# Graph network on one core: six of 32 columns of a convolution iteration from the table on chip, not four

## The chip, the cores and the metric

The kernel runs on one core of a Trainium2 chip. The metric is device time in microseconds of one execution; the lower the better. The kernel before takes 14742.57 us, the median of three runs (14740.69 to 14744.67).

The engines of the core are named as the profile names them: PE (TensorE, matrix products), DVE (VectorE), ACT (ScalarE), POOL (GpSimd, which here only issues indirect DMAs), SP (SyncE, which issues the plain DMAs). PEld is the weight loading of PE.

## The reference

Four graph layers run one after the other on the same graph of 6250 nodes (64 features) and 200,000 edges; edges are sorted by `dst`. Each takes `h = relu(layernorm(x))` and adds its result to `x`. The change is in the first of them, three rounds of a convolution:

```python
def hgcn_forward(x, W, b, edge_weight, edge_row, edge_col):
    h = proj(expmap0(x, c), c)
    for i in range(L):                                  # L = 3
        mv = proj(mobius_matvec(W[i], h, c), c)
        h = proj(mobius_add(mv, hyp_bias, c), c)
        ht = logmap0(h, c)
        msgs = edge_weight[:, None] * ht[edge_col]      # gather a row per edge
        agg = segment_sum(msgs, edge_row, N_NODES)      # sum them per node
        h = proj(expmap0(agg, c), c)
        ht = relu(logmap0(h, c))
        h = proj(expmap0(ht, c), c)
    return h
```

The other three layers are two attention layers and one message network; each also gathers one row per edge and sums over the edges of a node.

## The kernel before, in words

Edges are first sorted on the device into buckets of 128 nodes (49 node tiles), padded so that a group of 256 edges (two columns of 128) belongs to one node tile. There are 832 groups. A pass over all groups is a loop of 52 iterations (`ITER`), each with 16 steps (`BODY`); a step handles one group, so an iteration has 32 columns. The first step group is written out ahead of the loop, and what lags behind is written out after it (`steps`). There are six passes: three convolutions (`GCN`), attention, message network, attention.

In a convolution pass the work of a step `u` is spread over the engines, which meet at semaphores only; each engine runs its own list in order.

- POOL (`gathers`, L441) fetches the table rows of a column with one indirect DMA from `table` in memory into the ring `G`, which holds the 32 columns of one iteration. Column pair `q` may be refilled when the sum of its last group is done (`agg_ready`). SP loads the indices for it, half an iteration at a time (L394), and waits for the gathers that used them.
- In a convolution the last two of 16 steps are not gathered (`fetched(n)` is 14): their four columns come from a copy of the table on chip, split in three bf16 parts (`table_parts`). DVE takes the row numbers of these columns (`choose`, at step 10), PE spreads them over all partitions (`spread`, at step 13, f32 products with the identity, into `ps_code`), ACT subtracts the partition's own number and writes `code` as bf16 (`codes`, L1353). It waits until all one-hots of the iteration have been made from the old `code`. Then, for each of the 49 tiles, DVE compares `code` with the tile's number (`tile_hots`, L760), which gives a one-hot matrix of 128 x 512, four columns wide, and PE multiplies it with the tile of the table, four products of 192 columns (`rows_from_table`, L1460), summed over the tiles in four accumulators, two to a bank (`ps_rows`). Steps 0 to 11 take four tiles each, step 12 the last one. Eight buffers hold one-hots (`SLOTS`); a tile's may be made when the tile eight before it has been used. At step 13 DVE adds the three parts and writes the rows into `G` (`take_rows`, L769), and PE may begin the next iteration's first tile only after that.
- For each step DVE makes two weighted one-hots of the edges' nodes (`weighted_one_hot`, L721), PE multiplies them with the rows in `G` (`sums`, L1435) into one of two banks (`ps_a`), and DVE adds the result to the node tile's sums (`add_up`, L866). DVE does that one step later (`lag` is 1), after the one-hots of the step; PE waits for the add-up of the group two before (`acc_done`) ahead of each sum.

At the head of each iteration DVE loads the 24 tile numbers of its groups into registers (`tiles_of`, L704). In the first convolution pass it also unpacks two further pieces of the sorted edges there (`unpack`, L1109 to L1121), for 48 of the 52 iterations.

Of the kernel before, what the change touches and what calls it, by code (L numbers as in the profile page):

```python
# [51 lines left out]
ON_CHIP = 4  # L52
SLOTS = 8
TILES_A_STEP = 4
STEPS_N = TP // 4
# [45 lines left out]
def build(nc, d, out):  # L101
    with ExitStack() as ctx:
# [3 lines left out]
        def sem(name):  # L106
# [29 lines left out]
                    for h in range(2)]  # L136
# [80 lines left out]
        code = OHB[:, :, :, :].rearrange("p q s c -> p (q s c)")[:, 0:ON_CHIP * P]  # L217
        tile_rows = [t_.bitcast(BF16) if t_ is v_flat else t_ for t_ in
                     (OHT[:, :, :].rearrange("p r e -> p (r e)"), v_flat)]

        def tile_hot(t):
            at = t % SLOTS // 2 * (ON_CHIP * P)
            return tile_rows[t % 2][:, at:at + ON_CHIP * P]

# [13 lines left out]
        ps_code = bank[4]  # L238
        ps_rows = [bank[2], bank[3], bank[7], bank[0]]
# [37 lines left out]
        tile_ready, tile_used = sem("tile_ready"), sem("tile_used")  # L277
# [174 lines left out]
        def _(v):  # L452
# [255 lines left out]
            def run_pass(n, tregs):  # L708
# [44 lines left out]
                def tile_hots(i, u):  # L753
# [106 lines left out]
                def add_up(g, r, t):  # L860
# [3 lines left out]
                    if kind == GCN:  # L864
                        acc = sums_of[:, bass.ds(t, 1), :].rearrange("p a c -> p (a c)")
                        v.tensor_tensor(acc, acc, ps_a[r % 2][:, 0:D], ALU.add).then_inc(acc_done, 1)  # L866
# [8 lines left out]
                lag = {GCN: 1, ATT: 8, MLP: 7}[kind]  # L875

                def step(u, i, t):
# [50 lines left out]
                    if live(0) and u == 10:  # L928
                        choose(i + 1)
                    if live(0) and u == 13:  # L930
                        take_rows(i)
                    if live(lag):
                        add_up(g - lag, (u - lag) % 8, t[u - lag + LAG])
# [308 lines left out]
        def _(a):  # L1242
# [105 lines left out]
            def codes(n):  # L1348

                def made(i):  # L1350
# [4 lines left out]
                made(0)  # L1355
                with a.Fori(1, ITER + 1) as i:
                    made(i)
# [12 lines left out]
            for layer in range(LAYERS):  # L1370
# [9 lines left out]
                codes(layer)  # L1380
# [13 lines left out]
        def _(pe):  # L1394
# [36 lines left out]
            def sums(g, q, r, n, parts, w):  # L1431

                need(pe, acc_done, g + (n * NG - 1))
                for c in range(2):
                    o = pe.matmul(ps_a[r % 2][:, 0:w], OH[:, q, c, :], parts[c], start=c == 0, stop=c == 1)  # L1435
# [238 lines left out]
```

## Time and profile before

| | |
|---|---|
| median of three runs | 14742.57 us |
| the profiled execution | 14747.3 us |
| its span, first to last instruction | 14745.3 us |
| mean granted clock of TensorE | 0.671 |
| busy: PE, PEld | 9539.8 us (65%), 8557.1 us (58%) |
| busy: DVE, ACT, POOL | 10272.8 us (70%), 3696.0 us (25%), 10593.6 us (72%) |
| POOL, gathers (L441) | 9360 of 969 ns |

```profile
PE   0000007777778888788887888887555555788887
DVE  7870007777776666766667888888766666888888
ACT  1000000000000000000002666665222222666666
POOL 3777777777767777677776777675677776777776
PEclk9985558888888888788887555555555555555555
```

The strips cut the span in 40 slices of 369 us; a digit is the busy share of a slice in tenths, and for PEclk the granted clock. Slices 0 to 5 are the sorting, 6 to 21 the three convolution passes (2222 to about 7930 us), with a clock of 7 to 8 tenths, and the rest the other three passes at 5 tenths. A clock of 1.0 is 2.4 GHz, 0.5 is 1.2 GHz. Engines run side by side, so that no share of busy time is by itself the time that its engine costs.

### The profile page before, as it was taken

The numbers are of one execution on the slowest core, as the hardware profiler recorded it, in microseconds if no ns is written. First come the engines' busy times: TensorE is split into PE (matmuls) and PEld (weight loads), VectorE is DVE, ScalarE is ACT, GpSimd is POOL, SyncE is SP. The second block draws the span as 40 slices with busy tenths as digits, with TensorE's granted clock in tenths as the row PEclk, the third lists the DMA queues.
The fourth block names the chain that finished last, engine by engine and source line by source line (L and its number), as shares of the span: only waits on it lengthen the run. The fifth ranks groups of instructions, "written<-read, shape, count | busy, mean of one in ns | idle before, by whom it ended". The sixth has DMA issues, their size and how long they took to land.

```text
span 14745.3 us, 373775 instructions
## 1 busy us (share of the span) xinstructions
PE 9539.8 (65%) x89162; PEld 8557.1 (58%) x89163; DVE 10272.8 (70%) x48212; ACT 3696.0 (25%) x12116; POOL 10593.6 (72%) x10932
## 2 busy tenths in 40 slices
PE   0000007777778888788887888887555555788887
PEld 0000007777767777677776777776444444777777
DVE  7870007777776666766667888888766666888888
ACT  1000000000000000000002666665222222666666
POOL 3777777777767777677776777675677776777776
PEclk9985558888888888788887555555555555555555
DMA  2111112222211111111111111111111111111111
GB/s 100 26 25 26 26 28 46 41 42 41 37 27 27 27 27 27 27 27 27 27 27 27 27 26 26 26 26 21 28 27 27 27 27 23 32 28 27 27 27 28
DMA packets 499837, 446.20 MB, mean 30 GB/s; under 512 B 291533, under 2 KB 316749, under 8 KB 498254
## 3 DMA queue, kind: packets, MB, share of 16 engines
q0 software_dynamic: 349696, 337.89, 13.9%
q1 hardware_dynamic: 149454, 102.38, 2.5%
q14 instruction: 650, 5.32, 0.1%
q8 instruction: 37, 0.61, 0.0%
HBM read 368.39 MB, written 65.20 MB: 29 GB/s over the span
## 4 chain that ended last, share of the span: by engine, by line
PE 32%; DVE 23%; issue 18%; POOL 13%; DVEq 8%; DMA 5%; ACT 1%; POOLq 0%; ACTq 0%; SPq 0%
PE bank L1460 16%; PE bank L1435 10%; POOL packed L422 10%; DMA G<-table,idx 4%; DVEq L704 3%; POOL G L441 3%; DVE r_gm L778 2%; DVE OH L721 2%; PE bank L1517 2%; DVE OHB L732 2%; PE bank L1529 2%; DVE ACC L872 1%; DVE e_arg L823 1%; PE bank L1448 1%; DVEq L706 1%
## 5 line engine op out<-in xcount | busy, mean ns | idle before, releaser
L441 POOL DMA_INDIRECT G<-table,idx x9360 | 9069.1, 969 | 3429.9 <-issue 2384.3
L1460 PE MATMUL bank<-UZ,OHT 128*128 128x192 bf16 x15600 | 2085.4, 260 | 537.3 <-DVE OHT L760 537.3
L1435 PE MATMUL bank<-G,OH 128*128 128x64 f32 x9984 | 1687.0, 301 | 590.7 <-DVE OH L721 461.4
L422 POOL DMA_INDIRECT packed<-Y,slab_pos x1568 | 1524.3, 972 | 670.8 <-issue 495.0
L1460 PE MATMUL bank<-UZ,V 128*128 128x192 bf16 x14976 | 1993.4, 259 | 0.0
L1435 PEld LDWEIGHTS bank<-G,OH 128*128 128x128 f32 x9984 | 1497.5, 217 | 762.0 <-DVE OH L721 688.3
L1460 PEld LDWEIGHTS bank<-UZ,OHT 128*128 128x128 bf16 x15600 | 1503.6, 111 | 577.9 <-DVE OHT L760 555.8
L1353 ACT ACTIVATE OHB<-bank,const 128x512 bf16<-128x512 f32 x159 | 109.3, 687 | 6711.8 <-PE bank L1448 6711.8
L1435 PE MATMUL bank<-ZR,OH 128*128 128x65 f32 x6656 | 1765.2, 418 | 0.0
L1435 PEld LDWEIGHTS bank<-ZR,OH 128*128 128x128 f32 x6656 | 1623.7, 334 | 0.2
L721 DVE TENSOR_SCALAR OH<-const,DL,W 128x128 f32<-128x128 f32 x4992 | 1566.8, 370 | 0.2 <-issue 0.2
L1529 PE MATMUL bank<-ER,OHT 128*128 x9984 | 995.6, 174 | 733.9 <-DVE negm_lo L807 547.7
L760 DVE TENSOR_SCALAR OHT<-OHB 128x512 bf16<-128x512 bf16 x3900 | 1164.8, 299 | 379.4 <-issue 379.1
L1460 PEld LDWEIGHTS bank<-UZ,V 128*128 128x128 bf16 x14976 | 1405.1, 104 | 17.3
L866 DVE TENSOR_TENSOR ACC<-ACC,bank 128x64 f32 x2496 | 551.1, 221 | 1233.5 <-PE bank L1435 1190.3
L1529 PEld LDWEIGHTS bank<-ER,OHT 128*128 128x128 bf16 x9984 | 782.1, 104 | 1031.4 <-issue 902.4
L760 DVE TENSOR_SCALAR V<-OHB 128x512 bf16<-128x512 bf16 x3744 | 1133.0, 303 | 0.0
L1517 PE MATMUL bank<-const,V 128*128 128x128 f32 x3328 | 1114.6, 439 | 21.9 <-ACT V L1319 21.8
L1448 PE MATMUL bank<-const,chosen 128*128 128x128 f32 x1272 | 219.8, 327 | 1293.6 <-DVE chosen L496 1293.6
L732 DVE TENSOR_TENSOR OHB<-iota_b,DLw 128x256 bf16<-128x256 bf16 x2496 | 1047.5, 420 | 6.2 <-issue 6.2
L1506 PE MATMUL bank<-ident_b,OHB 128*128 128x128 bf16 x4992 | 1009.0, 305 | 40.7 <-DVE OHB L732 40.7
L1448 PEld LDWEIGHTS bank<-const,chosen 128*128 128x128 f32 x1272 | 193.4, 231 | 1294.2 <-DVE chosen L496 1294.2
(281 smaller groups left out, 18436.1 us busy)
## 6 DMA issues: line engine op xcount, KB each, us to landing
G<-table,idx POOLq DMA_INDIRECT x9360, 2.5
packed<-Y SPq DMA_DIRECT2D x42, 640.0 KB, 17.7
UZ<-packed SPq DMA_DIRECT2D x104, 256.0 KB, 2.7
Y<-in_payload SPq DMA_DIRECT2D x98, 256.0 KB
packed<-Y,slab_pos POOLq DMA_INDIRECT x1568
table<-Y SPq DMA_DIRECT2D x6, 1690.0 KB, 5.5
idx<-SRC SPq DMA_DIRECT2D x624, 8.0 KB
X<-in_x SPq DMA_DIRECT2D x1, 1568.0 KB, 8.2
```

The lines of the kernel that those rows point to most:

```text
L422: pool.indirect_dma_start(out=packed_rows, out_offset=bass.IndirectOffsetOnAxis(ap=slab_pos[:, h, c:c + 1], axis=0), in_=slab[:, h, c, :], ...
L441: pool.indirect_dma_start(out=G[:, 2 * q + c, :], out_offset=None, in_=table, in_offset=bass.IndirectOffsetOnAxis(ap=idx[:, h, j:j + 1], a ...
L721: o = v.tensor_scalar(OH[:, q, c, :], iota, DL[:, at], W[:, at], ALU.is_equal, ALU.mult)
L732: v.tensor_tensor(OHB[:, q, :, :], iota_b[:, :].unsqueeze(1).to_broadcast([P, 2, P]), DLw[:, 2 * u:2 * u + 2].unsqueeze(2).to_broadcast([P ...
L760: v.tensor_scalar(tile_hot(tile), code, float(tile), None, ALU.is_equal).then_inc(tile_ready, 1)
L866: v.tensor_tensor(acc, acc, ps_a[r % 2][:, 0:D], ALU.add).then_inc(acc_done, 1)
L1435: o = pe.matmul(ps_a[r % 2][:, 0:w], OH[:, q, c, :], parts[c], start=c == 0, stop=c == 1)
L1448: o = pe.matmul(ps_code[:, c * P:(c + 1) * P], chosen[:, c:c + 1].to_broadcast([P, P]), ident, start=True, stop=True)
L1460: o = pe.matmul(ps_rows[c // 2][:, c % 2 * 3 * D:(c % 2 + 1) * 3 * D], tile_hot(tile)[:, c * P:(c + 1) * P], table_parts[:, tile, :, :].re ...
L1506: o = pe.matmul(ps_m[r % 2][:, c * P:(c + 1) * P], OHB[:, q, c, :], ident_b[:, :], start=True, stop=True)
L1517: o = pe.transpose(ps_x[r % 2][:, c * P:(c + 1) * P], V[:, r % 4, c, :], ident)
L1529: pe.matmul(e[:, c:c + 1], one, ER3[:, bass.ds(t, 1), k], start=k == 0, stop=k == 2)
```

## The change

Six instead of four columns of an iteration come from the table on chip, so the last three of 16 steps are not gathered (`fetched(n)` is 13). A tile's one-hot is 128 x 768 and takes six products; the six accumulators fill three banks, and `take_rows` has three reductions. The codes take two banks, and two activations of ACT.

One tile in three (tiles 2, 5, ..., 47: 16 of 49) gets its one-hot from ACT, as relu(1 - (tile - code)^2) with two activations, the second of which waits for the first (`squared`). PE waits for it on a semaphore of its own (`tile_made`). There are seven buffers for one-hots instead of eight, in other places: `OHT`, `V`, `OHB`, `ZR`; `code` lies in `E8S`.

The sums of the steps go round three banks, and DVE adds them up two steps later instead of one (`GCN_LAG`). PE waits ahead of a sum for the add-up of the last group that used its bank (`sums_behind`). `choose` moves from step 10 to 3, `spread` from step 13 to 6, and it uses transposes in place of f32 products. ACT makes the codes of the next iteration after its own tiles of this one, and waits for all one-hots of the iteration from both engines.

```diff
-ON_CHIP = 4
-SLOTS = 8
+ON_CHIP = 6
+SLOTS = 7
 TILES_A_STEP = 4
+GCN_LAG = 2
+SHARE = 3
...
-        code = OHB[:, :, :, :].rearrange("p q s c -> p (q s c)")[:, 0:ON_CHIP * P]
+        code = E8S[:, :, :].rearrange("p q c -> p (q c)")[:, 0:ON_CHIP * P]
...
+        by_scalar = [t for t in range(T) if SHARE and t % SHARE == SHARE - 1]
+        by_vector = [t for t in range(T) if t not in by_scalar]
...
-        ps_code = bank[4]
-        ps_rows = [bank[2], bank[3], bank[7], bank[0]]
+        ps_code = [bank[4], bank[7]]
+        ps_rows = [bank[2], bank[3]] + ([bank[0]] if ON_CHIP > 4 else [])
+        ps_sums = [bank[5], bank[6], bank[1]]
+        sums_bank = [u % 3 for u in range(BODY - 1)] + [1]
+        sums_behind = [next(k for k in range(1, BODY) if sums_bank[(u - k) % BODY] == b) for u, b in enumerate(sums_bank)]
...
                     for tile in range(u * TILES_A_STEP, min((u + 1) * TILES_A_STEP, T)):
+                        if tile in by_scalar:
+                            continue
                         need(v, tile_used, j + max(tile - SLOTS + 1, 0))
...
-                lag = {GCN: 1, ATT: 8, MLP: 7}[kind]
+                lag = {GCN: GCN_LAG, ATT: 8, MLP: 7}[kind]
...
-                    if live(0) and u == 10:
+                    if live(0) and u == 3:
                         choose(i + 1)
...
-                    need(a, tile_ready, i * T + n * ITER * T)
-                    a.activation(code, ps_code[:, 0:ON_CHIP * P], ACT.Identity, bias=own_row).then_inc(code_ready, 1)
+                    need(a, tile_ready, i * n_v + n * ITER * n_v)
+                    need(a, tile_made, i * n_a + n * ITER * n_a)
+                    for h in range(0, ON_CHIP, 4):
+                        wide = min(ON_CHIP - h, 4) * P
+                        o = a.activation(code[:, h * P:h * P + wide], ps_code[h // 4][:, 0:wide], ACT.Identity, bias=own_row)
+                    o.then_inc(code_ready, 1)
+
+                def tiles(i):
+                    if n_a:
+                        a.wait_ge(code_ready, i + (n * (ITER + 1) + 1))
+                    for k, tile in enumerate(by_scalar):
+                        need(a, tile_used, i * T + (n * ITER * T + max(tile - SLOTS + 1, 0)))
+                        a.activation(tile_hot(tile), code, ACT.Square, scale=-1.0, bias=bins[:, tile:tile + 1]).then_inc(squared, 1)
+                        a.wait_ge(squared, i * n_a + (n * ITER * n_a + k + 1))
+                        a.activation(tile_hot(tile), tile_hot(tile), ACT.Relu, scale=-1.0, bias=ones[:, 0:1]).then_inc(tile_made, 1)
...
+                codes(0)
+                tiles(0)
+                codes(1)
+                with a.Fori(1, ITER) as i:
+                    tiles(i)
+                    codes(i + 1)
...
-            def sums(g, q, r, n, parts, w):
+            def sums(g, q, to, behind, n, parts):
 
-                need(pe, acc_done, g + (n * NG - 1))
+                need(pe, acc_done, g + (n * NG + 1 - behind))
...
-                        o = pe.matmul(ps_code[:, c * P:(c + 1) * P], chosen[:, c:c + 1].to_broadcast([P, P]), ident,
-                                      start=True, stop=True)
+                        o = pe.transpose(ps_code[c // 4][:, c % 4 * P:(c % 4 + 1) * P], chosen[:, c:c + 1].to_broadcast([P, P]), ident)
...
-                        pe.wait_ge(tile_ready, i * T + (n * ITER * T + tile + 1))
+                        if tile in by_scalar:
+                            pe.wait_ge(tile_made, i * len(by_scalar) + (n * ITER * len(by_scalar) + by_scalar.index(tile) + 1))
+                        else:
+                            pe.wait_ge(tile_ready, i * len(by_vector) + (n * ITER * len(by_vector) + by_vector.index(tile) + 1))
...
-                        if u == 13:
+                        if u == 6:
                             spread(i + 1)
```

## Rows read from the trace of the kernel before

**Rows 1.** Windows: stretch, length, busy of PE, PEld, DVE, ACT, POOL; clock, DMA

```profile
5000.00:5500.00 500.00, 407.10 (x3767) 382.17 (x3764) 336.23 (x1407) 9.62 (x14) 380.25 (x394) 0.86 0.17 27
```

**Rows 2.** Groups, second pass, 4500 to 6000: line, count; busy, mean ns; idle before

```profile
L441 POOL DMA_INDIRECT G<-table,idx x1179 | 1142.5, 969 | 359.2 <-issue 320.5 <-PE bank L1435 38.7
...
L760 DVE TENSOR_SCALAR OHT<-OHB 128x512 bf16<-128x512 bf16 x1052 | 312.6, 297 | 107.0 <-issue 107.0
```

**Rows 3.** Timeline of ACT, first and last code, first two passes: start, us, instruction

```profile
2228.54 0.69 ACT L1353 ACTIVATE OHB<-bank,const 128x512 bf16<-128x512 f32 x1 [1194.60 <-PE bank L1448]
...
4089.53 0.69 ACT L1353 ACTIVATE OHB<-bank,const 128x512 bf16<-128x512 f32 x1 [33.80 <-PE bank L1448]
...
4155.00 0.69 ACT L1353 ACTIVATE OHB<-bank,const 128x512 bf16<-128x512 f32 x1 [28.74 <-PE bank L1448]
...
6007.91 0.69 ACT L1353 ACTIVATE OHB<-bank,const 128x512 bf16<-128x512 f32 x1 [36.12 <-PE bank L1448]
```

**Rows 4.** Timeline of PE, one iteration of the second pass

```profile
5004.84 0.49 PE L1460 MATMUL bank<-UZ,OHT 128*128 128x192 bf16 x4
...
5014.68 0.82 PE L1460 MATMUL bank<-UZ,OHT 128*128 128x192 bf16 x4 [1.98 <-DVE OHT L760]
...
5020.17 0.49 PE L1460 MATMUL bank<-UZ,OHT 128*128 128x192 bf16 x4
...
5021.49 0.58 PE L1435 MATMUL bank<-G,OH 128*128 128x64 f32 x4
5021.91 0.49 PE L1460 MATMUL bank<-UZ,OHT 128*128 128x192 bf16 x4
...
5040.60 0.49 PE L1460 MATMUL bank<-UZ,OHT 128*128 128x192 bf16 x4
```

**Rows 5.** Timeline of PE: first pass, both ends; second pass, next restart

```profile
2809.43 0.82 PE L1460 MATMUL bank<-UZ,OHT 128*128 128x192 bf16 x4 [6.57 <-DVE OHT L760]
...
2832.44 0.49 PE L1460 MATMUL bank<-UZ,OHT 128*128 128x192 bf16 x4
...
5050.09 0.82 PE L1460 MATMUL bank<-UZ,OHT 128*128 128x192 bf16 x4 [2.08 <-DVE OHT L760]
...
5053.23 0.49 PE L1460 MATMUL bank<-UZ,OHT 128*128 128x192 bf16 x4
```

**Rows 6.** Timeline of DVE, second pass, the end of an iteration

```profile
5005.85 1.01 DVE L769 TENSOR_REDUCE G<-bank 128x128 f32<-128x384 f32 x2
5007.63 0.22 DVE L866 TENSOR_TENSOR ACC<-ACC,bank 128x64 f32 x1 [0.77 <-PE bank L1435]
5007.81 0.60 DVE L721 TENSOR_SCALAR OH<-const,DL,W 128x128 f32<-128x128 f32 x2
...
5011.50 0.22 DVE L866 TENSOR_TENSOR ACC<-ACC,bank 128x64 f32 x1
5014.28 0.34 DVE L760 TENSOR_SCALAR OHT<-OHB 128x512 bf16<-128x512 bf16 x1 [2.56 <-issue]
```

**Rows 7.** Timeline of DVE, first pass, the end of an iteration

```profile
2837.84 0.21 DVE L866 TENSOR_TENSOR ACC<-ACC,bank 128x64 f32 x1
...
2844.82 0.29 DVE L760 TENSOR_SCALAR OHT<-OHB 128x512 bf16<-128x512 bf16 x1 [2.20 <-issue]
```

**Rows 8.** Windows around that end in the second pass; columns as in 1

```profile
5006.00:5008.00 2.00, 1.15 (x10) 1.18 (x11) 1.24 (x4) 0.00 (x0) 1.44 (x2) 1.00 0.18 27
...
5009.00:5010.00 1.00, 0.59 (x3) 0.62 (x4) 0.00 (x0) 0.24 (x1) 0.71 (x1) 0.50 0.23 33
...
5019.00:5020.00 1.00, 1.00 (x15) 1.00 (x12) 1.00 (x5) 0.00 (x0) 0.69 (x2) 1.00 0.07 13
```

**Rows 9.** Groups of ACT by form, whole span

```profile
L1312 ACT ACTIVATE OH<-OHB,const 128x256 f32<-128x256 bf16 x1664 | 825.0, 496 | 34.5 <-DVE OHB L732 17.8 <-issue 9.9 <-PE bank L1435 6.8
...
L1353 ACT ACTIVATE OHB<-bank,const 128x512 bf16<-128x512 f32 x159 | 109.3, 687 | 6711.8 <-PE bank L1448 6711.8
```

**Rows 10.** Timeline of PE, attention, two transposes

```profile
8199.65 0.67 PE L1517 MATMUL bank<-const,V 128*128 128x128 f32 x2
```

More of the change, by code:

```diff
@@ L216, in build @@
         chosen = sb("chosen", [P, ON_CHIP])
[L217 to L219 removed]
+        code = E8S[:, :, :].rearrange("p q c -> p (q c)")[:, 0:ON_CHIP * P]
+        slot_homes = [(OHT[:, :, :].rearrange("p r e -> p (r e)"), 0), (OHT[:, :, :].rearrange("p r e -> p (r e)"), P * BODY // 2),
+                      (v_flat.bitcast(BF16), 0), (v_flat.bitcast(BF16), P * BODY // 2),
+                      (OHB[:, :, :, :].rearrange("p q s c -> p (q s c)"), 0),
+                      (OHB[:, :, :, :].rearrange("p q s c -> p (q s c)"), P * BODY // 2),
+                      (ZR[:, :, :, :].rearrange("p r s c -> p (r s c)").bitcast(BF16), 0)]
+        by_scalar = [t for t in range(T) if SHARE and t % SHARE == SHARE - 1]
+        by_vector = [t for t in range(T) if t not in by_scalar]
         def tile_hot(t):
[L222 to L223 removed]
+            home, at = slot_homes[t % SLOTS]
+            return home[:, at:at + ON_CHIP * P]
         u_parts = U[:, :, :].rearrange("p t c -> p (t c)").bitcast(BF16).rearrange("p (k t c) -> p k t c", k=2, c=D)
@@ L932, in step @@
                     if live(lag):
-                        add_up(g - lag, (u - lag) % 8, t[u - lag + LAG])
+                        add_up(g - lag, (u - lag) % BODY, t[u - lag + LAG])
                 def split_attributes(i):
@@ L1346, in mlp_pass, with gcn_pass, codes @@
                 steps(a, body, 1)
-            def codes(n):
-                def made(i):
+            def gcn_pass(n):
+                n_v, n_a = len(by_vector), len(by_scalar)
+                def codes(i):
                     a.wait_ge(code_spread, i + (n * (ITER + 1) + 1))
-                    need(a, tile_ready, i * T + n * ITER * T)
-                    a.activation(code, ps_code[:, 0:ON_CHIP * P], ACT.Identity, bias=own_row).then_inc(code_ready, 1)
-                made(0)
-                with a.Fori(1, ITER + 1) as i:
-                    made(i)
+                    need(a, tile_ready, i * n_v + n * ITER * n_v)
[18 more added lines that the diff above has]
+                    codes(i + 1)
             a.wait_ge(s_const, 16)
@@ L1379, in _ @@
                 nodes_fn(ACT.Ln)
-                codes(layer)
+                gcn_pass(layer)
             serve(ACT.Sqrt, res3[:, 0:2, :], args3[:, 0:2, :])
@@ L1429, in node_product @@
                     products(i, i % 2)
-            def sums(g, q, r, n, parts, w):
-                need(pe, acc_done, g + (n * NG - 1))
+            def sums(g, q, to, behind, n, parts):
+                need(pe, acc_done, g + (n * NG + 1 - behind))
                 for c in range(2):
-                    o = pe.matmul(ps_a[r % 2][:, 0:w], OH[:, q, c, :], parts[c], start=c == 0, stop=c == 1)
+                    o = pe.matmul(to, OH[:, q, c, :], parts[c], start=c == 0, stop=c == 1)
                 o.then_inc(agg_ready, 1)
@@ L1478, in body @@
                             pe.wait_ge(taken[u - fetched(n)], i + (n * ITER + 1))
-                        sums(g, u % 8, u % 2, n, [G[:, 2 * u + c, 0:D] for c in range(2)], D)
+                        sums(g, u % 8, ps_sums[sums_bank[u]][:, 0:D], sums_behind[u], n, [G[:, 2 * u + c, 0:D] for c in range(2)])
                 steps(pe, body, 0)
@@ L1549, in step @@
                         pe.wait_ge(zr_ready, g + (kb - 6))
-                        sums(g - 7, (u - 7) % 8, r, n, [ZR[:, r, c, :] for c in range(2)], ROW)
+                        sums(g - 7, (u - 7) % 8, ps_a[r % 2][:, 0:ROW], 2, n, [ZR[:, r, c, :] for c in range(2)])
                 steps(pe, with_tiles(step), 7)
```

5 lines of the change are left out of this document (3 added, 2 removed).

## The prediction

> **What bounds the kernel now.** I read the busy strips of the page first, then the three convolution passes, since the change touches nothing else. In a stretch of the second pass GpSimd is busy for 380 of 500 us, TensorE for 407 and VectorE for 336 [rows 1], so busy time alone doesn't name the bound. The groups of lines with their idle time do: GpSimd issued 1179 row gathers in 1500 us, one per 1.272 us, and its idle time before them is 359.2 us, 0.30 for each, nearly all of it issue [rows 2]. It never waited. An iteration holds 16 steps of two columns; two steps come from the table on chip, so 28 columns are gathered: 28 x 1.272 = 35.6 us. The period, from ScalarE's code instruction (one per iteration, 53 in a pass), is (6007.91 - 4155.00) / 52 = 35.63 us, and 35.79 us in the first pass [rows 3]. So GpSimd's queue sets the period of all 156 iterations.
>
> The timeline of TensorE shows what lies behind it. At full clock the 16 table matmuls of a step (four tiles, four columns) take 1.32 us, 82.5 ns each, and the sum of the step 0.42 us [rows 4]. TensorE starts at 5014.68 and ends its last tile at 5040.60 + 0.49 = 5041.09 [rows 4]; the same stretch in the first pass lasts 23.5 us [rows 5], because there TensorE rarely waits for a gather. From rows: 49 x 4 x 0.0825 + 12 x 0.42 + 2.0 for the half clock (below) = 23.2, so the model of this stretch fits. The slack of TensorE and VectorE behind GpSimd is thus a few us per iteration in the second and third pass and nearly nothing in the first. That is the whole question: the change takes 2 x 1.272 = 2.54 us from GpSimd and gives TensorE 98 more matmuls.
>
> **The change, part by part, for one iteration.**
>
> GpSimd: 26 x 1.272 = 33.07 us. SyncE waits for one gather fewer; its index loads have an iteration's lead.
>
> TensorE, table matmuls: 49 x 6 x 82.5 ns = 24.26 us instead of 16.17, in line, since a tile's rows are accumulated in order and nothing else can run on the engine. Sums of steps 0 to 11 between them: 12 x 0.42 = 5.04 us.
>
> Spreading the codes moves from step 13, in TensorE's idle stretch, to step 6, in the dense one. Six transposes: two of f32 128x128 take 0.67 us at half clock [rows 10], so 6 x 0.67 / 2 / 2 = 1.0 us. The two ends are nothing and, at the price of a full f32 product (the sum of a step is two of them, 0.42 us), 6 x 0.21 = 1.3 us; I take 1.0, by the nearest row.
>
> The end of an iteration. After the last table matmul VectorE, which waits for it in take_rows with everything of steps 13 to 15 queued behind, runs three reductions, an add-up, a pair of weighted one-hots, an add-up, a pair, an add-up. Two reductions take 1.01 us [rows 6], three 1.5; add-up to next pair is 0.18, a pair 0.6 or 0.5 to the next start [rows 6]. With 0.15 us to notice the matmul: 0.15 + 1.5 + 0.2 + 0.5 + 0.2 + 0.5 + 0.2 = 3.25 us. Then the loop comes back: from the end of the last add-up (5011.72) to the next iteration's first one-hot (5014.28) 2.56 us pass [rows 6], in which the engine branches and loads its tile numbers. First one-hot to first matmul: 0.40 [rows 4, 6], about 0.47 for a wider one. Together 6.3 us without a table matmul. TensorE does sums 13, 14 and 15 in it and can't start the next tiles, because take_rows must first empty the banks and VectorE must have made tile 0. The longer lag of the add-ups and the third bank for the sums remove the waits of VectorE for a sum at each step; they are inside the 6.3 us and cost nothing more. Codes made earlier gain nothing: ScalarE's code instruction for the next iteration must still wait for all one-hots of this one, and that (two activations, under 1.4 us by [rows 9]) has 5 us until VectorE is back.
>
> Clock. In that gap the granted clock falls from 1.00 to 0.50, that is from 2.4 to 1.2 GHz, after TensorE did only scattered sums and the spread, and it is 1.00 again only some us after the dense work resumed [rows 8]. Two steps after the restart took 5.49 us (5014.68 to 5020.17) where 3.48 is the full-clock time: 2.0 us lost; at the next restart one step took 3.14 instead of 1.74: 1.4 lost [rows 4, 5]. I take 1.7 per iteration, with bounds 0 (the gap is shorter than before) and 3.5 (twice as long at the half clock).
>
> The Trainium skill, TensorE: Matmul & The Clock Gate, section "HAM oscillation — how this bites in real kernels", says that each wait between groups of matmuls puts the clock back, so that every group starts cold. The trace agrees: 0.50 after the gap [rows 8].
>
> VectorE: 33 one-hots of 768 instead of 49 of 512. One of 512 has 297 ns [rows 2]; at 1.5 times that, the upper bound, 33 x 0.446 = 14.7 us against 14.6. With 24 us busy in 35.6 [rows 1] it isn't the bound inside the dense stretch. Seven slots instead of eight let one-hots run six tiles ahead, which are over 3 us of TensorE's work: no stall. Gone or not, this relief isn't on the path.
>
> ScalarE: 16 one-hots of two dependent activations each. An activation of 256 has 496 ns, one of 512 has 687 [rows 9]: 768 by that slope is 0.88 us, by 1.5 times the larger 1.03. The second waits for the first to be written, and behind it waits the next tile's, so a tile costs 1.8 us (1.76 to 2.25, with 0.1 us per hand-over at the upper end). TensorE now waits for these tiles too, and behind such a wait stand the tiles that follow and the sum of the step. It needs one every three tiles: 18 x 0.0825 + 0.75 x 0.42 = 1.80 us. Close, but tiles 2 and 5 are made in the gap, and the slots give a lead. No cost at 1.8.
>
> Sum for passes two and three: 24.26 + 5.04 + 1.0 + 0.16 (end of the last matmul after its issue slot) + 1.7 + 6.3 = 38.5 us, against 35.63: +2.83. In the first pass 48 iterations unpack edges on VectorE between the loop's return and the first one-hot: 2838.05 to 2844.82, that is 6.77 us in place of 2.56 [rows 7]. So 38.5 + 4.2 = 42.7 against 35.79: +6.9. Total: 104 x 2.83 + 48 x 6.9 + 4 x 2.7 = 294 + 331 + 11 = +636 us. The profiled execution took 14747.3 us (span 14745.3), 5 above the median of the runs, 14742.6; on that median 15380.
>
> **The rivals.**
> *GpSimd stays the pace (faster).* If TensorE could start the next iteration's tiles right at the end of the last, its 32 us at full clock (24.26 + 16 x 0.42 + 1.0) would hide behind 33.07 us: 104 x 2.56 + 52 x 2.72 = 408 us less, 14335. For: the gathers, the queue that bounds now, shrink by 7%. Against: it needs a gap under about 1 us, and 6.3 us follow from instructions that the change leaves in place; the first pass already runs the longer gap. It decides where gap and clock loss together are 4.1 us an iteration below mine (636 / 156). Chance 0.07, and 0.03 for something in between that lands within 0.2% (29 us, about what a measurement of this kernel tells from no change).
> *ScalarE becomes the bound (slower still).* It starts tile 8 when tiles 0 and 1 are used, 2 us after the restart, then makes 14 more (8 to 47): period = 6.5 + 2.0 + 14 p + 1.0. At p = 1.8 that is 34.7, hidden; it decides from p = 2.07. At 2.25 it is 41.0, +2.5 on 156 iterations: 15770. For: the pair is serial and within 0.27 us of the point. Against: the rows' slope. Chance 0.11.
> The Trainium skill, ScalarE: Activation LUTs, section "Rules for kernel authors", advises VectorE, not ScalarE, for relu, add and multiply, being up to about three times faster in bf16; the rows agree (297 against 687 ns at 512), and by it this rival would weigh more.
> *The clock stays full.* The gap shrinks, and if the clock held through it, 1.7 us go: 36.8 and 41.0. 104 x 1.17 + 48 x 5.2 + 4 = 375: 15120. For: the gap is 6.3 us against 9.4 (5005.33 to 5014.68 [rows 4]). Against: in it TensorE works only 1.3 us. Chance 0.13.
>
> **How the numbers follow.** My forecast has 0.66, ScalarE 0.11, the held clock 0.13, GpSimd 0.07, no change 0.03. Slower by over 0.2%: 0.90; within: 0.03; faster: 0.07. The range 15060 to 15730 takes in the held clock, reaches nearly to ScalarE's worst case, and holds a gap 1.5 us to either side (about 235 us).
>
> **What would show it.** Right: periods of ScalarE's code near 38.5 us, near 42.7 in the first pass; GpSimd's idle time before gathers no longer all issue but ended by TensorE's sums; 24 table matmuls in 1.98 us at full clock; TensorE's idle before table matmuls ended by VectorE's first one-hot; a clock of 0.50 after each restart. Wrong: gathers still back to back with a period near 33; or TensorE waiting at every third tile for ScalarE (then p is over 2.07); or no half clock at the restart. If the first pass grows no more than the others, the unpacking was hidden after all.

## The result and the profile after

The changed kernel takes 15230.6 us, the median of four runs, against 14741.6: a ratio of 1.0345, 95% interval 1.0323 to 1.0366. Slower, 489 us more. Three of the four runs took 15228.4 to 15231.5 us, the fourth 15335.0. The profiled execution took 15228.4 us (span 15226.6), 481.3 us of span above the one before.

The chain of work that ended last, by line: from the page of the kernel before, then of the kernel after.

```profile
PE bank L1460 16%; PE bank L1435 10%; POOL packed L422 10%; DMA G<-table,idx 4%; DVEq L704 3%; POOL G L441 3%; DVE r_gm L778 2%; DVE OH L721 2%; PE bank L1517 2%; DVE OHB L732 2%; PE bank L1529 2%; DVE ACC L872 1%; DVE e_arg L823 1%; PE bank L1448 1%; DVEq L706 1%
...
PE bank L1492 27%; POOL packed L433 9%; PE bank L1465 7%; DMA G<-table,idx 5%; DVEq L715 3%; POOL G L452 3%; DVE r_gm L791 2%; DVE OHB L743 2%; DVE ACC L885 1%; PE bank L1549 1%; PE bank L1561 1%; DVE e_arg L836 1%; DVE r_a L794 1%; DVEq L717 1%; DVE e_w L831 1%
```

GpSimd's busy time has fallen from 10593.6 to 10221.7 us and ScalarE's has more than doubled, from 3696.0 to 8221.8, but the chain says what counts: the share of the table matmuls in it has grown from 16% (L1460) to 27% (L1492).

The timeline of ScalarE, kernel after: the first and last of 53 codes in the first two convolution passes (L1370; two activations shown as one row), which answer to [rows 3].

```profile
2227.81 1.05 ACT L1370 ACTIVATE E8S<-bank,const 128x512 bf16<-128x512 f32 x2 [1193.63 <-PE bank L1478]
...
4400.06 1.05 ACT L1370 ACTIVATE E8S<-bank,const 128x512 bf16<-128x512 f32 x2
...
4466.94 1.05 ACT L1370 ACTIVATE E8S<-bank,const 128x512 bf16<-128x512 f32 x2 [28.21 <-PE bank L1478]
...
6417.41 1.05 ACT L1370 ACTIVATE E8S<-bank,const 128x512 bf16<-128x512 f32 x2
```

The period is (4400.06 - 2227.81) / 52 = 41.77 us in the first pass, where it was 35.79, and 37.51 us in the second, where it was 35.63; the third has 37.51 too, and had 35.63. So 52 x (5.98 + 1.88 + 1.87) = 506 us are lost in the three passes. Of the other 25 us, the stretch behind the last code of the third pass is 30 us shorter, and the stretches between the passes are 5 longer. That last stretch holds the other layers, which no edit here is meant to touch, and yet it ran from 6789 to 6858 us in the kernels of this document (6821 before, 6792 after); why is open.

The waits of GpSimd in the kernel after, second pass, 4600 to 6000: total us, times, longest.

```profile
POOL G L452 <- issue: 249.8, 790, 1.7
POOL G L452 <- PE bank L1465: 221.4, 185, 5.3
```

Before, a gather waited 0.30 us, nearly always on issue [rows 2]. Now 185 gathers, five for each of 37 iterations, wait for TensorE's sums, up to 5.3 us: GpSimd is no longer the pace but is held back.

TensorE's timeline of the kernel after, second pass: a restart, and the end of that iteration with the next restart; it answers to [rows 4].

```profile
5299.73 2.10 PE L1492 MATMUL bank<-UZ,OHT 128*128 128x192 bf16 x12 [1.72 <-DVE OHT L773]
...
5305.68 0.58 PE L1465 MATMUL bank<-G,OH 128*128 128x64 f32 x4
...
5308.50 0.66 PE L1492 MATMUL bank<-UZ,OHB 128*128 128x192 bf16 x6
...
5310.48 0.58 PE L1465 MATMUL bank<-G,OH 128*128 128x64 f32 x4
...
5317.68 0.82 PE L1478 MATMUL bank<-const,chosen 128*128 128x128 f32 x6
5318.34 0.56 PE L1465 MATMUL bank<-G,OH 128*128 128x64 f32 x4
...
5330.73 0.66 PE L1492 MATMUL bank<-UZ,ZR 128*128 128x192 bf16 x6
...
...
5337.26 2.10 PE L1492 MATMUL bank<-UZ,OHT 128*128 128x192 bf16 x12 [1.71 <-DVE OHT L773]
```

The sum of the period can be read off. At full clock a step's 24 table matmuls take 5308.50 to 5310.48 = 1.98 us, 82.5 ns each. The first two steps after the restart, to the start of the second sum, take 5305.68 - 5299.73 = 5.95 us where 2 x 1.98 + 0.42 = 4.38 is the full-clock time: 1.57 lost. The spread takes 0.66. The last tile ends at 5330.73 + 0.66 = 5331.39, and the next begins 5.87 us later. 294 x 0.0825 + 12 x 0.42 + 0.66 + 0.16 + 1.57 + 5.87 = 37.56. (The 0.16 is the tail of the last matmul, as in the prediction.)

VectorE's timeline of the kernel after at that end, which answers to [rows 6].

```profile
5331.43 1.49 DVE L782 TENSOR_REDUCE G<-bank 128x128 f32<-128x384 f32 x3 [1.83 <-PE bank L1492]
...
5334.11 0.21 DVE L879 TENSOR_TENSOR ACC<-ACC,bank 128x64 f32 x1
5336.69 0.78 DVE L773 TENSOR_SCALAR OHT<-E8S 128x768 bf16<-128x768 bf16 x2 [2.37 <-issue]
```

The gap is 2.93 us until the last add-up has ended, 2.37 for the loop's return, 0.57 from the first one-hot to the first matmul.

ScalarE's timeline of the kernel after, and (last row) its group of waits in a 1400 us stretch of the second pass.

```profile
5281.88 0.94 ACT L1378 ACTIVATE OHT<-E8S,const 128x768 bf16<-128x768 bf16 x1 [0.54 <-PE bank L1492]
...
5283.69 0.92 ACT L1378 ACTIVATE V<-E8S,const 128x768 bf16<-128x768 bf16 x1
...
L1378 ACT ACTIVATE OHT<-E8S,const 128x768 bf16<-128x768 bf16 x150 | 139.1, 927 | 178.5 <-PE bank L1492 178.5
```

A tile costs ScalarE 5283.69 - 5281.88 = 1.81 us, and it is ScalarE that waits for TensorE to free a slot, not the other way round.

### The profile page after: what moved, and what is told of

It is laid out like the page before. It is cut to its first block, busy times and chain, and to the rows that moved or that the text cites. A ratio compares the mean times of both kernels' runs of the same rounds, so it can differ in the third digit from the quotient of the medians.

```text
span 15226.6 us, 406408 instructions
## 1 busy us (share of the span) xinstructions
PE 10496.4 (69%) x104132; PEld 9638.2 (63%) x104133; DVE 10286.9 (68%) x45872; ACT 8221.8 (54%) x17267; POOL 10221.7 (67%) x10620
## 4 chain that ended last, share of the span: by engine, by line
PE 39%; DVE 22%; issue 15%; POOL 12%; DVEq 7%; DMA 5%; ACT 1%; POOLq 0%; ACTq 0%; SPq 0%
PE bank L1492 27%; POOL packed L433 9%; PE bank L1465 7%; DMA G<-table,idx 5%; DVEq L715 3%; POOL G L452 3%; DVE r_gm L791 2%; DVE OHB L743 2%; DVE ACC L885 1%; PE bank L1549 1%; PE bank L1561 1%; DVE e_arg L836 1%; DVE r_a L794 1%; DVEq L717 1%; DVE e_w L831 1%
## 5 line engine op out<-in xcount | busy, mean ns | idle before, releaser
L452 POOL DMA_INDIRECT G<-table,idx x9048 | 8697.6, 961 | 4283.4 <-issue 2255.5
L1492 PE MATMUL bank<-UZ,OHT 128*128 128x192 bf16 x13104 | 1458.4, 263 | 492.0 <-DVE OHT L773 492.0
L1492 PEld LDWEIGHTS bank<-UZ,OHT 128*128 128x128 bf16 x13104 | 1214.8, 106 | 534.9 <-DVE OHT L773 510.2
L1492 PE MATMUL bank<-UZ,V 128*128 128x192 bf16 x13104 | 1399.9, 259 | 0.0
L1492 PE MATMUL bank<-UZ,OHB 128*128 128x192 bf16 x13104 | 1320.0, 247 | 0.0
L1492 PEld LDWEIGHTS bank<-UZ,V 128*128 128x128 bf16 x13104 | 1221.9, 106 | 15.4
L1307 ACT ACTIVATE OHT<-bank 128x256 bf16<-128x256 f32 x832 | 319.5, 384 | 1667.2 <-PE bank L1591 1667.2
L1492 PEld LDWEIGHTS bank<-UZ,OHB 128*128 128x128 bf16 x13104 | 1131.3, 101 | 1.0
L1378 ACT ACTIVATE OHT<-E8S,const 128x768 bf16<-128x768 bf16 x624 | 578.6, 927 | 948.7 <-PE bank L1492 948.7
L773 DVE TENSOR_SCALAR OHT<-E8S 128x768 bf16<-128x768 bf16 x1560 | 576.5, 378 | 759.3 <-PE bank L1492 375.6
L1307 ACT ACTIVATE OHT<-bank,const 128x256 bf16<-128x256 f32 x1664 | 788.3, 474 | 533.0 <-PE bank L1538 496.4
```

Source lines behind the costliest of these rows:

```text
L452: pool.indirect_dma_start(out=G[:, 2 * q + c, :], out_offset=None, in_=table, in_offset=bass.IndirectOffsetOnAxis(ap=idx[:, h, j:j + 1], a ...
L1307: return a.activation(OHT[:, r, :], ps_m[r % 2][:, 0:GE], ACT.Identity, scale=scale, bias=bias)
L1378: a.activation(tile_hot(tile), code, ACT.Square, scale=-1.0, bias=bins[:, tile:tile + 1]).then_inc(squared, 1)
L1492: o = pe.matmul(ps_rows[c // 2][:, c % 2 * 3 * D:(c % 2 + 1) * 3 * D], tile_hot(tile)[:, c * P:(c + 1) * P], table_parts[:, tile, :, :].re ...
```

## The experiments

Each ratio below is against the kernel before, run on the same chip. Each kernel is the changed one with the edit shown.

### e1: four columns, all else of the change

```diff
-ON_CHIP = 6
+ON_CHIP = 4
```

> Four columns on chip again (28 gathers, four products a tile), all other edits of the change kept: ScalarE's third, three banks, longer lag, early spread, seven slots. Theory (TensorE's 98 added products, in series with the end of the iteration, are the loss): TensorE needs 16.2 + 5.0 + 0.4 + 1.6 + 5.9 = 29.1 us, in the first pass 33.3, both under GpSimd's 28 x 1.272 = 35.6, so GpSimd is the pace again in all three passes and the time is that of the kernel before, 14740 within 30 us. Rival (the hand-overs with ScalarE, the spread or the lag cost the time): it stays over 14900. Rival ScalarE as the pace: periods over 35.6 us and waits of TensorE for ScalarE's tiles.

Measured: 14740.0 us, ratio 0.999 (0.998 to 0.9999). The waits of GpSimd, second pass, 4600 to 6000, in this kernel:

```profile
POOL G L452 <- issue: 312.4, 1025, 0.3
POOL G L452 <- PE bank L1465: 19.8, 65, 0.3
```

No wait is over 0.3 us; GpSimd is the pace again, and at this pace the other edits together cost nothing: the loss needs the two columns. What an edit costs TensorE would not show here, behind GpSimd; e2, e4 and e5 take ScalarE's third, the spread and the lag one at a time at six columns. The third bank and the seven buffers have no run of their own. The time is also a sum of two differences: the periods of 35.43, 35.34 and 35.33 us are 50 us less over the passes, and the last stretch, the longest of all here, is 37 more.

### e3: the added columns without their products

```diff
-                        for c in range(ON_CHIP):
+                        for c in range(ON_CHIP) if tile in (0, T - 1) else range(4):
```

> Six columns as in the change (26 gathers, one-hots of 768, three reductions), but the products of two of the six columns are left out for all tiles except the first and the last: 94 products fewer, so those rows are not what they should be. Theory (TensorE's products are the loss): TensorE would need 29.7 us, 33.9 in the first pass; then GpSimd's 33.07 or ScalarE is next: 5.9 + 1.3 + 14 x 1.8 + 0.7 = 33.1 us, and in the first pass, whose gap is 4.2 longer, 37.3. Time 14742 - 104 x 2.4 - 4 x 2.5 + 48 x 1.5 = 14560, within 60. If ScalarE's limit is not there in the first pass (period 33.9): 14380. Rival (the products cost nothing, the gap or the waits do): over 15000.

Measured: 14833.3 us, ratio 1.0053 (1.0036 to 1.007); periods 38.97, 34.90 and 34.96 us. A miss: it gives back most of the loss, so the products are the loss, but not the 1.3% gain expected. The waits of TensorE's weight loads in this kernel, 4600 to 6000 (total us, times, longest), show who stopped it:

```profile
PEld bank L1492 <- DVE OHT L773: 83.9, 40, 2.4
PEld bank L1492 <- ACT V L1380: 77.7, 149, 0.9
```

With lighter tiles ScalarE is late: 368 such waits in 40 iterations over its four buffers (V, the largest, is shown), at some nine of its 16 tiles. The period of 34.9 is near what the prediction's ScalarE rival gave at 1.8 us a tile (34.7). My expectation here had left out 0.8 us for which ScalarE waits for a slot after the restart and some 1.5 us from its last tile to TensorE's end. In the changed kernel that limit is 2.6 us below the period.

### e2: all one-hots by VectorE

```diff
-SHARE = 3
+SHARE = 0
```

> Six columns, but all 49 one-hots by VectorE, none by ScalarE. Theory (TensorE sets the period): a step costs VectorE 4 one-hots of about 0.28 us, 0.6 and 0.2, that is 1.9 us against 2.4 of TensorE, so nothing changes: 15230 within 30 us, period 37.6 us. Rival (ScalarE's serial pair paces TensorE): faster by 100 us or more. Rival (VectorE was the bound and needed the relief): slower by over 100 us, VectorE without idle time in the dense stretch.

Measured: 15260.4 us, ratio 1.0342 (1.0325 to 1.0359), the ratio of the full change. In this kernel ScalarE's third neither costs nor gains; the periods of the second and third pass are 37.49, and e7 below shows that a period of 37.5 hides small gains.

### e5: add-ups one step behind, as before

```diff
-GCN_LAG = 2
+GCN_LAG = 1
```

> The change with add-ups one step later, as before, not two. Theory (TensorE sets the period, VectorE has time to wait inside a step): nothing inside the dense stretch; at the end of an iteration VectorE waits for the sum of step 14 before it goes back, 0.3 to 0.6 us: 15230 to 15330. Rival (the longer lag is what keeps TensorE fed): slower by over 200 us.

Measured: 15428.2 us, ratio 1.0447 (1.043 to 1.0465); periods 42.91, 38.85, 38.84. Slower than the change by 150 us (by the ratios) to 200 (by the medians), where at most 100 was expected: a miss. TensorE's timeline of this kernel at the end of an iteration:

```profile
5304.97 0.66 PE L1492 MATMUL bank<-UZ,ZR 128*128 128x192 bf16 x6
...
5312.55 2.10 PE L1492 MATMUL bank<-UZ,OHT 128*128 128x192 bf16 x12 [2.51 <-DVE OHT L773]
...
5319.80 0.58 PE L1465 MATMUL bank<-G,OH 128*128 128x64 f32 x4
```

VectorE reaches the reductions later, since it waits for sums in front of them, and waits for the last sum once more: the gap is 6.92 us instead of 5.87. And the two steps behind it take 7.25 instead of 5.95. This is one of the longer ends; over 51 iterations of the second pass the means are 6.69 and 6.52 us, against 5.85 and 6.01 in the changed kernel. A longer gap came with a longer stretch at half clock.

### e4: the spread back into the idle time

```diff
-                    if live(0) and u == 3:
+                    if live(0) and u == 10:
                         choose(i + 1)
...
-                        if u == 6:
+                        if u == 13:
                             spread(i + 1)
```

> The change with choose back at step 10 and spread back at step 13, so the six transposes run in TensorE's idle stretch. Theory: they leave the dense stretch, 0.66 us of each of 156 iterations: 103 us faster, 15130 (15050 to 15200, since the clock's rise may shift). The codes then come 0.7 + 1.2 us after the last tile, before VectorE is back 5 us after it. Rival (the early spread is needed, codes come late): slower than 15230, with VectorE waiting for the codes.

Measured: 15183.4 us, ratio 1.0288 (1.0271 to 1.0305), inside the range at its upper end. The first pass gains (40.73 for 41.77); the others don't (37.44 and 37.51), although 0.66 us of transposes have left their dense stretch. e7 shows more on that.

### e6: the next iteration's first one-hots made at the end of this one

```diff
+                def first_hots(i):
+                    v.wait_ge(code_ready, i + (n * (ITER + 1) + 1))
+                    for tile in early:
+                        v.tensor_scalar(tile_hot(tile), code, float(tile), None, ALU.is_equal).then_inc(tile_ready, 1)
...
                     if live(0) and u == 13:
                         take_rows(i)
+                    if live(0) and u == BODY - 1:
+                        first_hots(i + 1)
```

> The change, and VectorE makes the one-hots of tiles 0, 1, 3, 4 and 6 of the next iteration at the end of step 15 (after the codes are there), not after the loop's return. Theory (the gap at the end of an iteration is in series with TensorE's work, and VectorE's way back through the loop is 2.4 us of it): TensorE restarts 3.4 us after its last tile instead of 5.9, and in the first pass it works on seven tiles while VectorE unpacks. Periods 33.6 to 35.2 us (by what the clock gives back), first pass 37.5 to 38.5: 14720, 14600 to 14840. Rival (TensorE isn't held by VectorE's one-hots there, or ScalarE is next at once): over 15100.

Measured: 15220.3 us, ratio 1.0316 (1.0298 to 1.0333). A plain miss. TensorE's timeline of this kernel:

```profile
5302.67 0.66 PE L1505 MATMUL bank<-UZ,ZR 128*128 128x192 bf16 x6
...
5307.75 1.09 PE L1478 MATMUL bank<-G,OH 128*128 128x64 f32 x4 [1.55 <-DVE ACC L885]
5308.63 2.13 PE L1505 MATMUL bank<-UZ,OHT 128*128 128x192 bf16 x12
...
5315.17 0.58 PE L1478 MATMUL bank<-G,OH 128*128 128x64 f32 x4
```

TensorE no longer waits for a one-hot but, one instruction earlier, for the add-up that frees the bank of sum 15, which VectorE now does behind the one-hots. The gap is 5308.63 - 5303.33 = 5.30 us, 0.57 shorter. The two steps behind it take 6.54 us, 0.59 longer. The period stays at 37.50.

### e7: that, the last one-hots ahead of the reductions, and the unpacking between steps

```diff
                     if live(0) and u == 13:
+                        weighted_one_hot(g + 1, (u + 1) % 8)
+                        weighted_one_hot(g + 2, (u + 2) % 8)
                         take_rows(i)
+                        first_hots(i + 1)
...
-                    unpack(i + AHEAD)
-                    body(None, i)
+                    body(None, i, {4: 0, 8: 1})
```

> As the run before, and more: the weighted one-hots of steps 14 and 15 are made ahead of take_rows, the next iteration's first one-hots directly after it, and the unpacking of the first pass goes between steps 4 and 5 and steps 8 and 9. Theory: TensorE restarts 2.1 us after its last tile, with three sums in between; it needs 24.3 + 6.7 + 0.7 + about 1.0 = 32.7 us plus what the clock takes, so GpSimd's 26 x 1.272 = 33.07 or a little more sets the period in all three passes: 33.1 to 34.2, 14420 (14330 to 14560), faster than both kernels by over 1%. Rival (ScalarE's 16 x 1.8 + 1.1 + its blocked time is next): 34.5 or more, with waits of TensorE for ScalarE's tiles.

Measured: 15024.5 us, ratio 1.0183 (1.0166 to 1.02); periods 37.54, 37.49, 37.49. A miss of 600 us. TensorE's timeline of this kernel:

```profile
5000.50 0.66 PE L1508 MATMUL bank<-UZ,ZR 128*128 128x192 bf16 x6
...
5004.32 1.96 PE L1481 MATMUL bank<-G,OH 128*128 128x64 f32 x8 [1.85 <-DVE ACC L885]
5006.07 2.13 PE L1508 MATMUL bank<-UZ,OHT 128*128 128x192 bf16 x12
...
5012.99 0.58 PE L1481 MATMUL bank<-G,OH 128*128 128x64 f32 x4
```

Again a wait for an add-up that now stands behind the new work; the gap is 5006.07 - 5001.16 = 4.91 us. The two steps take 6.92. Gap and two steps together: 11.82 us in the changed kernel, 11.84 in e6, 11.83 here. What one lost the other gained, to 0.02 us.

The record of the granted clock shows what the three have in common. Windows of one period: two of the changed kernel, then the stretch at half clock of e6 and of e7; columns as in [rows 1].

```profile
5333.71:5340.54 6.83, 5.12 (x29) 4.68 (x30) 3.93 (x16) 2.48 (x4) 2.71 (x3) 0.50 0.15 21
5340.54:5371.26 30.72, 29.58 (x338) 29.31 (x337) 20.25 (x71) 27.25 (x32) 22.06 (x24) 1.00 0.15 24
...
5306.25:5313.08 6.83, 5.33 (x32) 5.15 (x33) 3.88 (x16) 2.68 (x3) 3.23 (x3) 0.50 0.10 16
...
5004.50:5011.33 6.83, 6.83 (x40) 6.49 (x40) 3.34 (x14) 2.26 (x3) 1.89 (x2) 0.50 0.12 16
```

In each the clock stands at 0.50 for 6.83 us and then at 1.00 for 30.72, together 37.55 us. It does so in every iteration of the second and third pass of the changed kernel, e2, e6, e7 and e8, and their periods are all 37.5. From the restart to the rise of the clock it is 3.28 us in the changed kernel, 4.45 in e6, 5.26 in e7. So an earlier restart only put more matmuls into the stretch at half clock, which did not get shorter, not even in e7, where TensorE was busy through all of it. Why the two stretches have these lengths no run here shows. For the reader it means that a period of 37.5 swallows gains: e7's end is 0.96 us shorter at no gain, and so the missing gains of e2 and e4 do not show that ScalarE's third and the early spread are free.

### e8: the unpacking between steps, alone

```diff
                         step(u, i, t)
+                            if u in between:
+                                unpack(i + AHEAD, [between[u]])
...
-                    unpack(i + AHEAD)
-                    body(None, i)
+                    body(None, i, {4: 0, 8: 1})
```

> The change, with only the unpacking of the first pass moved from the head of the iteration to between steps 4 and 5 and steps 8 and 9. Theory (those 4.2 us lie in the gap in which TensorE has no tiles): the first pass gets the period of the others, 37.6 instead of 42.1: 48 x 4.5 = 216 us faster, 15015 (14990 to 15080). Rival (the first pass is longer for its transfers, not for VectorE): no change, 15230.

Measured: 15026.8 us, ratio 1.0186 (1.0169 to 1.0203), periods 37.58, 37.51, 37.51. All that e7 gained is the unpacking of the first pass.

### e9: matmuls that nothing reads, in the idle time

```diff
+                        for _ in range({13: 12, 15: 36}.get(u, 0)):
+                            pe.matmul(ps_rows[0][:, 0:P], ident_b[:, :], iota_b[:, :], start=True, stop=True)
```

> The change, with matmuls that nothing reads in TensorE's idle time: 12 of 128 columns after the sum of step 13 and 36 after that of step 15, some 2.6 us at full clock (an estimate from 82.5 ns for 192 columns). Theory (the half clock after the restart costs 1.6 us an iteration, and the idle gap brings it): in the second and third pass the clock holds, 104 x 1.6 = 166 us faster; in the first the gap is 10 us, too long for them: about 15075 (14990 to 15130). If they outlast the gap at half clock, up to 1 us an iteration slower instead. Rival (the clock falls for another reason than the gap, or its loss is hidden): 15230 or slower, with a granted clock of 0.50 at the restart.

Measured: 15096.0 us, ratio 1.0218 (1.0201 to 1.0235). The window of the second pass (columns as in [rows 1]) and TensorE's timeline, this kernel:

```profile
4600.00:5800.00 1200.00, 1171.57 (x13732) 1151.71 (x13729) 802.22 (x2836) 991.08 (x1135) 840.81 (x879) 1.00 0.17 25
```

```profile
5328.74 0.66 PE L1492 MATMUL bank<-UZ,ZR 128*128 128x192 bf16 x6
...
5332.95 2.17 PE L1513 MATMUL bank<-iota_b,ident_b 128*128 128x128 bf16 x36
5335.30 1.16 PE L1492 MATMUL bank<-UZ,OHT 128*128 128x192 bf16 x12 [0.18 <-DVE OHT L773]
...
5339.69 0.58 PE L1465 MATMUL bank<-G,OH 128*128 128x64 f32 x4
```

The gap is as long as before, 5335.30 - 5329.40 = 5.90 us. But the granted clock is 1.00 over the whole stretch (0.91 in the changed kernel), the two steps take 4.39, and the period is 35.95. This is the test of the clock by itself: 1.56 us of each period of 37.51 were its price. In the first pass, where the gap is longer, these matmuls cover less of it, and it stays at 41.67.

### e10: the gap taken out

As e7, and VectorE does the add-ups that TensorE waits for ahead of the reductions or right behind them, before the next one-hots. TensorE takes seven tiles in step 0 and one in step 1.

```diff
                         weighted_one_hot(g + 2, (u + 2) % 8)
+                        add_up(g - lag, (u - lag) % BODY, t[u - lag + LAG])
                         take_rows(i)
+                        for k in (1, 2):
+                            add_up(g + k - lag, (u + k - lag) % BODY, t[u + k - lag + LAG])
                         first_hots(i + 1)
...
+            def tiles_at(u):
+                if u < 2:
+                    return range(SLOTS) if u == 0 else range(SLOTS, 2 * TILES_A_STEP)
```

> As e7_next_ahead, but the add-up of step 11 goes ahead of take_rows and those of steps 12 and 13 directly behind it, before the next iteration's first one-hots, so that TensorE's sums of steps 14 and 15 no longer wait for them; and TensorE takes seven tiles in step 0 and one in step 1, so that it doesn't wait for the weighted one-hots of step 0. Theory (idle time of TensorE at the end of an iteration, and the half clock that it brings, are what keeps the period at 37.5): idle falls from 4 us to about 1.5 in pieces under 1 us, the clock holds, and GpSimd's 26 x 1.272 = 33.07 us is next: periods 33.1 to 34.2, 14420 (14330 to 14600), faster than both kernels. Rival (the half clock comes back whatever is saved, as in e6 and e7): periods of 37.5 us and 15025. Rival ScalarE: 34.5 to 36 us with waits of TensorE for its tiles.

Measured: 14438.9 us, ratio 0.9777 (0.9761 to 0.9793): faster than both kernels. Two restarts and their successors in TensorE's timeline of this kernel:

```profile
4382.29 0.66 PE L1516 MATMUL bank<-UZ,ZR 128*128 128x192 bf16 x6
...
4385.86 1.16 PE L1516 MATMUL bank<-UZ,OHT 128*128 128x192 bf16 x12
...
4418.87 1.16 PE L1516 MATMUL bank<-UZ,OHT 128*128 128x192 bf16 x12
...
4583.99 1.62 PE L1516 MATMUL bank<-UZ,OHT 128*128 128x192 bf16 x12
...
4618.65 2.10 PE L1516 MATMUL bank<-UZ,OHT 128*128 128x192 bf16 x12
```

The gap is 4385.86 - 4382.95 = 2.91 us, half of the 5.87 of the changed kernel. Most iterations restart at full clock and take 33.01 us; in others the clock still falls, and they take 34.66. The means are 33.74, 33.62 and 33.72.

### e11: e10 with eight matmuls in what is left idle

```diff
+                        for _ in range({13: 4, 14: 4}.get(u, 0)):
+                            pe.matmul(ps_rows[0][:, 0:P], ident_b[:, :], iota_b[:, :], start=True, stop=True)
```

> The rearranged version e10, with eight small matmuls that nothing reads in the idle time left at the end of an iteration: four of 128 columns after sum 13, four after sum 14, some 0.45 us together, while TensorE waits for an add-up anyway. In e10 the iterations whose first step ran at full clock took 33.0 us (restart 4385.86, next 4418.87), those whose first step ran at half clock 34.7 (4583.99, next 4618.65), and the mean over a pass was 33.6 to 33.7. If what decides which of the two it is, is how little TensorE does before the restart, all iterations go to 33.0 to 33.1: 156 x 0.65 = about 100 us less than e10's 14439, that is 14340 (14320 to 14400). Rival: so few matmuls change nothing, or GpSimd's 26 gathers hold the mean near 33.7 for another reason: 14425 to 14450.

Measured: 14361.2 us, ratio 0.9736 (0.972 to 0.9752), the fastest version; periods 33.81, 33.05, 33.05. The window of the second pass and GpSimd's waits from 4600 to 5800, this kernel:

```profile
4600.00:5800.00 1200.00, 1179.08 (x13360) 1163.79 (x13358) 868.31 (x3043) 1071.12 (x1264) 887.15 (x919) 1.00 0.16 26
```

```profile
POOL G L454 <- issue: 278.8, 915, 0.3
POOL G L454 <- PE bank L1484: 1.2, 4, 0.3
```

Full clock throughout this stretch, and GpSimd waits for nobody: 26 gathers are the pace. TensorE, busy for 98% of the stretch, is close to its own limit. In the first pass, where the clock still falls in some iterations, the eight matmuls gain nothing (33.81 for 33.74).

### e12: e10 with four columns

```diff
-ON_CHIP = 6
+ON_CHIP = 4
```

> The rearranged version e10 with four columns of the table instead of six. If the rearrangement is worth something only because the six columns made TensorE the pace, this version is back at GpSimd's 28 gathers, 35.6 us an iteration: the time of the kernel before, within 30 us (ratio 0.997 to 1.002). Rival: the rearrangement gains by itself, whatever the number of columns, since the kernel before also stood idle for 9.4 us at the end of an iteration: then up to 100 us below the kernel before (ratio 0.993 or less).

Measured: 14659.1 us, ratio 0.9938 (0.9922 to 0.9955). Neither theory as it stood. GpSimd's gathers in the second pass, 4600 to 5800, this kernel (count, busy, mean ns, idle before):

```profile
L454 POOL DMA_INDIRECT G<-table,idx x953 | 911.3, 956 | 290.4 <-issue 269.1 <-PE bank L1484 21.3
```

GpSimd is the pace, as the first theory has it, but at 1200 / 953 = 1.259 us a gather instead of 1.272 [rows 2], because one takes 956 ns instead of 969; periods 35.50, 35.13, 35.09. That is 69 us over the passes. Some 32 us more go after the last code of the third pass, where these kernels differ without a known reason. The cause of neither is settled, so it is not shown that the rearrangement itself gains at four columns. Against this version, two more columns are worth 14659 - 14439 = 220 us on medians from two chips, some 237 by the ratios (0.9938 - 0.9777).

## Why the prediction was right

The forecast of slower, by GpSimd's pace giving way to TensorE's chain, held: the bound moved as said, and the matmuls, the gap and the half clock behind it make up the new period. The size was 30% too large, +636 us predicted and +489 measured, and in the clock's part there is luck.

**The new bound.** The period was to be 38.5 us and is 37.51; 42.7 in the first pass and is 41.77. That pass was to be 4.2 us longer for the unpacking, and e8 takes 4.19 of it away (41.77 to 37.58).

**Terms.** Table matmuls 24.26 and sums 5.04: as predicted. The spread was mis-sized, 1.0 for 0.66: I took the duration of two transposes three times, but six in a row take 0.11 us each, less than three such pairs. The gap was mis-sized, 6.3 for 5.87: the stretch to the last add-up 3.25 for 2.93, the loop's return 2.56 for 2.37. In the 3.25 stood 0.15 us to notice the matmul, for which I had no row; the reductions start 0.04 us after the last tile's end (5331.39 to 5331.43). The gap holds four sums, not three: that of step 12 starts at 5331.22, right behind the last tile's products. The clock was 1.7 for 1.57, and e9 gives 1.56 for it by itself. These are 0.34 + 0.43 + 0.13 = 0.90 us an iteration. Over the passes the forecast was 636 - 506 = 130 us too high; the rest of the 147 lies outside them and is not explained.

**The clock as a term of its own.** Here the reasoning was too simple, though the forecast didn't suffer. I added gap and clock loss as if one could be had without the other. e6 and e7 made the gap 0.57 and 0.96 us shorter and the period didn't move, since the loss at half clock grew as much; e5 shows that it isn't a plain exchange either, for there both grew. So the terms of the sum are not separate causes: 1.57 us is what was lost at this one end, and the same sum for e7 has 4.91 and 2.54. That 1.7, read off a kernel with a gap of 9.35 us, came so near was luck. In the second and third pass time came back only where the fall itself was kept away, at least in most iterations: e9 by filling the gap, e10 and e11 by halving it. The Trainium skill, TensorE: Matmul & The Clock Gate, section "HAM oscillation — how this bites in real kernels", which the prediction cites, tells of a loop in which the wait is longer than the matmuls between two waits, and every group starts cold. The changed kernel's groups start cold as well (2.10 us for the first 12 matmuls after the restart against 1.16 in e9), with a gap of 5.87 us in a period of 37.5; those of e9 and e11 do not (1.00 over the stretch, with a gap in each iteration). So not every wait between groups brings the fall.

**ScalarE.** 1.80 predicted, 1.81 measured. It was no bound: it waits for TensorE's slots in the changed kernel, and e2 without it is no faster; e3 shows its limit at 34.9, near the 34.7 of the rival.

**The lag and the third bank.** "Cost nothing more" was right of the change as made, but it hid a gain: e5 without the longer lag is 1.3 us an iteration slower, in gap and clock. I looked only at what an edit costs in the version at hand, not at what the end of the iteration would be without it.

**GpSimd as the pace.** This rival had 0.07, rightly for the kernel as changed. But its condition, a gap under about 1 us, was too strict: I counted all 16 sums as TensorE's dense work, though four of them (12 to 15) lie inside the gap. 24.26 + 5.04 + 0.66 + 0.16 + 2.91 = 33.03, so a gap of 2.9 us at full clock already balances 26 x 1.272 = 33.07, and e11, with its end rearranged, lands at 14361, near the 14335 of that rival.

## What to carry to other kernels

When work is moved off the engine that sets the pace, sum the next engine's whole period, with the stretch where it stands still at the loop's end, before counting the gain: here 2.5 us saved on GpSimd cost TensorE 8.1 us of products, and it had only some 6 to spare (an estimate: 37.56 - 8.09 against 35.63). If shaving that stretch doesn't shorten the period, look at the granted clock behind it: fill the stretch or cut it much further (here to half), and test the clock's share by matmuls that nothing reads. And after each reordering ask which wait is next in line: in e6 and e7 it was an add-up that the reordering itself had put last.

## What the runs showed of the hardware

- Gap and the two steps behind it traded against each other to 0.02 us in three kernels (11.82, 11.84, 11.83). In these and two more (e2, e8) the clock stood at 0.50 for 6.83 us and at 1.00 for 30.72 us in every iteration of the second and third pass, so that periods of 37.5 us came out of quite different ends of an iteration.
- With the same end of an iteration, e10's clock fell in part of the iterations (0.98 in the window from 4600 to 5800, periods of 33.0 and 34.7 us); with eight small matmuls more in it, e11's did not in the second and third pass (1.00, 33.05).
- Six f32 transposes in a row took 0.66 us at full clock, 0.11 each; two alone are shown with 0.67 at half clock [rows 10].
